# Gated attention scanned in PSUM and normalised by ScalarE, ones rows by a DMA, one power for two norms

**Trace summary.** One profiled execution on the slowest core, in us unless ns is written; L12 is line 12 of the kernel. 1 busy time (PEld: TensorE's weight loads), 2 busy tenths in 40 slices (PEclk: granted clock), 3 DMA queues, 4 the chain that ended last, 5 costly groups with the idle time before them and its releaser, 6 DMA issues. The chain is left out here.

```text
span 2971.1 us, 38266 instructions
## 1 busy us (share of the span) xinstructions
PE 2525.6 (85%) x14090; PEld 1255.4 (42%) x14196; DVE 1480.5 (50%) x3071; ACT 1140.9 (38%) x2090; POOL 420.3 (14%) x417
## 2 busy tenths in 40 slices
PE   5785476999999999995646899964899999979998
PEld 3554432344434444342534455432344444435454
DVE  6995265555555555532256211144777777711110
ACT  1114142344444444443400333313266666643332
POOL 3556331000000000001533000022000000000000
PEclk8895786899999999997667999986699999989999
DMA  1003257121211212003130000004111111000001
GB/s 38 1 0 115 66 180 230 48 73 54 76 56 59 74 55 77 25 22 91 64 99 0 0 0 0 0 17 112 38 39 60 41 45 55 15 12 0 0 0 28
DMA packets 132079, 146.22 MB, mean 49 GB/s; under 512 B 32130, under 2 KB 87263, under 8 KB 131161
## 3 DMA queue, kind: packets, MB, share of 16 engines
q1 hardware_dynamic: 126808, 139.41, 15.3%
q0 software_dynamic: 5120, 4.78, 0.5%
HBM read 98.46 MB, written 45.19 MB: 48 GB/s over the span
## 5 line engine op out<-in xcount | busy, mean ns | idle before, releaser
L1595 DVE TENSOR_REDUCE smaa_table<-bank 128x4 f32<-128x512 f32 x576 | 377.6, 688 | 359.8 <-PE bank L1577 275.3
L1661 ACT ACTIVATE smaa_probs<-bank 128x512 f32<-128x512 f32 x576 | 323.9, 597 | 513.7 <-PE bank L1651 367.3
L1595 DVE TENSOR_REDUCE smba_table<-bank 128x4 f32<-128x512 f32 x576 | 369.8, 688 | 113.7 <-PE bank L1577 85.6
L1661 ACT ACTIVATE smba_probs<-bank 128x512 f32<-128x512 f32 x576 | 315.7, 600 | 206.6 <-PE bank L1651 143.6
L1677 PE MATMUL bank<-smaa_probs,smaa_vs 128*64 128x512 f32 (+3 forms) x1536 | 319.0, 508 | 4.3
L1577 PE MATMUL bank<-smbo_ks,smbo_qs 84*128 84x512 bf16 (+2 forms) x896 | 242.4, 322 | 31.3 <-PEq L1311 20.7
L1577 PE MATMUL bank<-smao_ks,smao_qs 72*128 72x512 bf16 (+2 forms) x896 | 240.6, 319 | 10.1 <-PEq L1311 4.9
L162 DVE SCALAR_TENSOR_TENSOR ffn_act<-bank,g_s,ffn_gate 128x512 f32<-128x512 f32 x64 | 48.0, 751 | 403.2 <-ACT ffn_gate L200 383.4
L208 ACT ACTIVATE ffn_act<-bank,g_sh 128x512 f32<-128x512 f32 x128 | 87.9, 687 | 387.7 <-PE bank L263 387.7
L1648 PE MATMUL bank<-smao_qs,smao_ks 74*128 74x512 bf16 (+3 forms) x768 | 232.6, 332 | 4.3 <-DMA smao_qs<-sma_m 2.0
L1648 PE MATMUL bank<-smbo_qs,smbo_ks 86*128 86x512 bf16 (+3 forms) x768 | 230.9, 331 | 4.7 <-ACT smba_probs L1661 3.0
(11 more groups left out here) (266 smaller groups left out, 3637.5 us busy)
## 6 DMA issues: line engine op xcount, KB each, us to landing
sma_v<-smap_vout SPq DMA_DIRECT2D x8, 2048.0 KB, 8.7
smaa_vs<-sma_v SPq DMA_DIRECT2D x16, 1024.0 KB, 10.2
smaa_spread<-sma_r SPq DMA_DIRECT2D x64, 256.0 KB
smao_qs<-sma_q SPq DMA_DIRECT2D x64, 144.0 KB
smao_ks<-sma_k SPq DMA_DIRECT2D x64, 144.0 KB
smbo_qs<-smb_q SPq DMA_DIRECT2D x64, 144.0 KB
smbo_ks<-smb_k SPq DMA_DIRECT2D x64, 144.0 KB
moe_wi<-in_L_ffn_wi_dram SPq DMA_DIRECT2D x16, 256.0 KB, 6.1
```

What stands on the lines that cost most here:

```text
L1595: nc.vector.tensor_reduce(out, src, AX.X, ALU.max).then_inc(m_taken, 1)
L1661: nc.scalar.activation(probs[:, g % NPB, n * 512:(n + 1) * 512], psS[(first_unit(g) + n) % NS][:, :], ACT.Exp).then_inc(p_ready, 1)
```

**Old kernel.**

| | before |
|---|---|
| median of 3 runs | 2971.18 us (2968.95 to 2973.51) |
| profiled execution | 2972.8 us, span 2971.1 us |
| busy, share of the span | TensorE 85%, VectorE 50%, ScalarE 38%, GpSimd 14% |
| gated attention, to 240 us | VectorE busy 199.3 us, TensorE 168.6, GpSimd 108.3, ScalarE 38.1 |
| first experts, 240 to 362 us | TensorE 64.8, GpSimd 65.1, ScalarE 46.4, VectorE 42.6 |
| q, k, v of the first softmax attention, 362 to 480 us | TensorE 79.9, VectorE 66.1, ScalarE 45.7, GpSimd 40.7 |
| its scores and outputs, 480 to 1389 us | TensorE 870.6, VectorE 461.9, ScalarE 368.7, GpSimd 16.7 |

**Task.**

```python
# gated attention: H = 16 heads of DK = DV = 8
q = softmax(h @ Wq); f = softmax(h @ Wf); v = h @ Wi       # over all 128 columns
S = S * f_t[..., None] + (1 - f_t)[..., None] * v_t[..., None, :]   # scan over 1024 tokens
o_t = einsum('bhk,bhkv->bhv', q_t * DK ** -0.5, S);  y = o @ Wo

# experts, on n = layernorm(x)
tokens = layer_norm(n, gamma, beta)        # a norm of a norm, same mean, eps in both
top1 = argmax(tokens @ gate.T)             # 8 experts, at most 256 tokens each
y = n + weight * (gelu(tokens @ wi[top1]) @ wo[top1])

# softmax attention, 16 heads, causal
y = softmax(q @ k.T * scale + bias) @ v @ Wo
```

**Patch.** In gated attention VectorE no longer writes the normalised chunk: it makes the bias -mean * rstd (`shift`), and ScalarE writes the chunk with it behind the copies of the chunk before. ScalarE also makes 1 - f, from PSUM. The product with 1 - f is written back to its PSUM bank and scanned from there, and TensorE may refill a bank when the scan over it has ended, not the product. In the experts one power over 16 columns gives the factor of the first norm and the product of both, in place of a chain of two powers over 8 columns with three small operations between; the order of statistics, scales and choices on VectorE is another; ScalarE runs a one-column Gelu ahead of the experts. In the softmax attentions a 2 x 1024 tile of ones is sent by a DMA to the two rows of all 16 heads, in place of a set of the whole key tile of 128 x 16384.

```diff
--- before.py
+++ after.py
@@ -315,7 +315,7 @@
         neg, total, inv = m.sb("neg", [P, TPC, 2]), m.sb("total", [P, TPC * 2]), m.sb("inv", [P, TPC * 2])
         e = m.sb("e", [P, TPC, 2, P])
         qT, fT, kT = (m.sb(n, [P, CPB, CHUNK]) for n in ("qT", "fT", "kT"))
-        kv = m.sb("kv", [P, 2, CHUNK])
+        one, nbias = m.sb("one", [P, 1]), m.sb("nbias", [P, TPC])
         S = m.sb("S", [P, CPB, DV, CHUNK])
         qS = m.sb("qS", [P, CPB, DV, CHUNK])
         psT, psL, psV, psQ, psF, psO = banks[0], banks[1:3], banks[3:5], banks[5], banks[6], banks[7]
@@ -331,7 +331,8 @@
         soft_ready = m.sem("soft_ready")
         qf_turned = m.sem("qf_turned")
         qf_ready = m.sem("qf_ready")
-        k_ready = m.sem("k_ready")
+        one_set = m.sem("one_set")
+        nbias_ready = m.sem("nbias_ready")
         v_ready = m.sem("v_ready")
         kv_ready = m.sem("kv_ready")
         s_ready = m.sem("s_ready")
@@ -359,14 +360,16 @@
 
             @block.vector
             def _(dve):
-                dve.sem_inc(k_ready, 1)
-                dve.sem_inc(kv_ready, 2)
+                dve.sem_inc(s_ready, 2)
                 dve.sem_inc(x_ready, 1)
 
                 x = lambda k: lambda j: X[:, bass.ds(k * TPC + j, 1), :]
 
-                def normalised(k):
-                    norm_result(norm, dve, k, x(k), lambda j: h[:, j, :]).then_inc(h_ready, 1)
+                def shift(k):
+                    dve.wait_ge(norm.root, k + 1)
+                    dve.wait_ge(h_ready, k + 1)
+                    dve.scalar_tensor_tensor(nbias[:, :], norm.mv[:, :, 0], -1.0, norm.rstd[:, :], ALU.mult, ALU.mult).then_inc(nbias_ready, 1)
 
                 def maxima(k):
                     dve.wait_ge(l_ready, k + 1)
@@ -379,23 +382,19 @@
                     dve.wait_ge(e_ready, k + 2)
                     nc.vector.reciprocal(inv[:, :], total[:, :]).then_inc(inv_ready, 1)
 
-                def one_minus(k, c):
-                    dve.wait_ge(qf_ready, k + 2)
-                    nc.vector.tensor_scalar(kT[:, c, :], fT[:, c, :], -1.0, 1.0, ALU.mult, ALU.add).then_inc(k_ready, 1)
                 def scan(k, c, v):
                     n = k * DV + v
                     dve.wait_ge(v_ready, n + 1)
                     if v == 0:
-                        dve.wait_ge(k_ready, k + 2)
-                    nc.vector.tensor_tensor(kv[:, v % 2, :], psV[v % 2][:, :], kT[:, c, :], ALU.mult).then_inc(kv_ready, 1)
-                    dve.wait_ge(kv_ready, n + 3)
-                    nc.vector.tensor_tensor_scan(S[:, c, v, :], fT[:, c, :], kv[:, v % 2, :],
+                        dve.wait_ge(qf_ready, k + 2)
+                    nc.vector.tensor_tensor(psV[v % 2][:, :], psV[v % 2][:, :], kT[:, c, :], ALU.mult).then_inc(kv_ready, 1)
+                    dve.wait_ge(kv_ready, n + 1)
+                    nc.vector.tensor_tensor_scan(S[:, c, v, :], fT[:, c, :], psV[v % 2][:, :],
                                                  0.0 if c == 0 else S[:, 0, v, CHUNK - 1:CHUNK], ALU.mult, ALU.add).then_inc(s_ready, 1)
 
                 norm_statistics(norm, dve, 0, x(0))
-                normalised(0)
+                shift(0)
                 maxima(0)
                 dve.wait_ge(loaded, 16 * LOADS)
                 for v in range(DV):
@@ -403,9 +402,8 @@
                     nc.vector.tensor_copy(wir[:, v, :].rearrange("p (h k) -> p h k", k=DV),
                                           wi[:, :].rearrange("p (h v) -> p v h", v=DV)[:, v, :].unsqueeze(2).to_broadcast([P, H, DV])).then_inc(spread, 1)
                 norm_statistics(norm, dve, 1, x(1))
-                normalised(1)
+                shift(1)
                 inverse(0)
-                one_minus(0, 0)
 
                 def add_output(k):
                     dve.wait_ge(o_ready, k + 3)
@@ -424,13 +422,11 @@
                                 inverse(k + 1)
                             if v == 0 and more:
                                 norm_statistics(norm, dve, k + 2, x(k + 2))
-                            if v == 5 and more:
-                                normalised(k + 2)
+                            if v == 2 and more:
+                                shift(k + 2)
                             scan(k, c, v)
                         if c or not first:
                             add_output(k - 1)
-                        if ahead:
-                            one_minus(k + 1, 1 - c)
                 batches(dve, batch)
                 add_output(NB * CPB - 1)
 
@@ -444,10 +440,12 @@
                 def read(k, c, v):
                     if v == 0:
                         pool.wait_ge(o_ready, k + 1)
-                    pool.wait_ge(s_ready, k * DV + v + 1)
+                    pool.wait_ge(s_ready, k * DV + v + 3)
                     nc.gpsimd.tensor_tensor(qS[:, c, v, :], S[:, c, v, :], qT[:, c, :], ALU.mult).then_inc(qs_ready, 1)
 
+                pool.memset(one[:, :], 1.0).then_inc(one_set, 1)
                 norm.gpsimd(pool, 0)
+                pool.wait_ge(h_ready, 2)
                 norm.gpsimd(pool, 1)
                 soften(0)
 
@@ -456,6 +454,7 @@
                         k = b * CPB + c
                         ahead = c + 1 < CPB or more
                         if more:
+                            pool.wait_ge(h_ready, k + 3)
                             norm.gpsimd(pool, k + 2)
                         for v in range(5):
                             read(k, c, v)
@@ -469,6 +468,14 @@
             def _(act):
                 act.sem_inc(e_ready, 1)
                 act.sem_inc(qf_ready, 1)
+                act.sem_inc(h_ready, 1)
+                def normalised(k):
+                    act.wait_ge(nbias_ready, k + 1)
+                    for j in range(TPC):
+                        last = nc.scalar.activation(h[:, j, :], X[:, bass.ds(k * TPC + j, 1), :], ACT.Identity,
+                                                    bias=nbias[:, j:j + 1], scale=norm.rstd[:, j:j + 1])
+                    last.then_inc(h_ready, 1)
 
                 def front(k, c):
                     act.wait_ge(turned, k + 1)
@@ -483,9 +490,13 @@
                     last.then_inc(e_ready, 1)
                     act.wait_ge(qf_turned, k + 1)
                     nc.scalar.copy(fT[:, c, :], psF[:, :])
+                    nc.scalar.activation(kT[:, c, :], psF[:, :], ACT.Identity, bias=one[:, 0:1], scale=-1.0)
                     nc.scalar.copy(qT[:, c, :], psQ[:, :]).then_inc(qf_ready, 1)
 
+                act.wait_ge(one_set, 1)
+                normalised(0)
                 front(0, 0)
+                normalised(1)
                 act.wait_ge(loaded, 16 * LOADS)
 
                 nc.scalar.mul(wor[:, :, :], wor[:, :, :], float(np.float32(DV ** -0.5))).then_inc(spread, 1)
@@ -494,6 +505,8 @@
                     for c in range(CPB):
                         if c + 1 < CPB or more:
                             front(b * CPB + c + 1, 1 - c)
+                        if more:
+                            normalised(b * CPB + c + 2)
                 batches(act, batch)
 
             @block.tensor
@@ -501,7 +514,7 @@
                 pe.sem_inc(o_ready, 2)
 
                 def turn(k):
-                    pe.wait_ge(h_ready, k + 1)
+                    pe.wait_ge(h_ready, k + 2)
                     for j in range(TPC):
                         last = nc.tensor.transpose(psT[:, j * P:(j + 1) * P], h[:, j, :], ident[:, :])
                     last.then_inc(turned, 1)
@@ -523,7 +536,7 @@
                     last.then_inc(qf_turned, 1)
 
                 def values(k, c, v):
-                    pe.wait_ge(kv_ready, k * DV + v + 1)
+                    pe.wait_ge(s_ready, k * DV + v + 1)
                     nc.tensor.matmul(psV[v % 2][:, :], wir[:, v, :], hT[:, c, :], start=True, stop=True).then_inc(v_ready, 1)
 
                 def output(k, c, j):
@@ -563,6 +576,7 @@
 
 
 def expert_ffn(nc, res, tag, ins):
 
 
 
@@ -586,8 +600,10 @@
         marks = m.sb("marks", [P, NT])
         stats, mv = m.sb("stats", [P, NT, 6]), m.sb("mv", [P, NT, 2])
         hold = m.sb("hold", [P, 1])
-        var1, var2, rstd1, rstd2 = (m.sb(n, [P, NT]) for n in ("var1", "var2", "rstd1", "rstd2"))
-        nscale, nbias, xscale, xbias = (m.sb(n, [P, NT]) for n in ("nscale", "nbias", "xscale", "xbias"))
+        spread, root = m.sb("spread", [P, 2, NT]), m.sb("root", [P, 2, NT])
+        rstd, nscale = root[:, 0, :], root[:, 1, :]
+        nbias, xscale, xbias = (m.sb(n, [P, NT]) for n in ("nbias", "xscale", "xbias"))
+        dummy = m.sb("dummy", [P, 1])
         tT = m.sb("tT", [P, 2, CHUNK])
         countdown = m.sb("countdown", [P, NE])
         keepmask = m.sb("keepmask", [P, NE, TPC + 1])
@@ -609,7 +625,7 @@
         cleared, zeroed, blank = m.sem("cleared"), m.sem("zeroed"), m.sem("blank")
         made, marked = m.sem("made"), m.sem("marked")
         stats_ready, mv_ready = m.sem("stats_ready"), m.sem("mv_ready")
```

(42 more changed lines are left out.)

**After the run.** The kernel now needs 1.8% less time.

The changed kernel took 2916.22 us (median of 4, 2915.74 to 2918.82) against 2970.06 us (median of 4, 2967.33 to 2973.51): a ratio of 0.982, 95% interval 0.9803 to 0.9837, 53.8 us less. The time lies inside the range of the forecast and 12 us above the 2904 us at which it was put. The executions that were profiled span 2971.1 and 2914.0 us.

The account below looks back on a forecast made before the run. One engine paces each changed stage, and stages run in sequence: VectorE in gated attention, GpSimd delaying the experts' scatter and softmax attentions' start. Gains of 24 + 17 + 26 = 67 us give 2904 us, range 2886 to 2926.

Parts of the forecast that it names:

- 26 forecast: Both softmax attentions: about 14 us gained, twice, without the key tile set; late bias load gives back 1 to 2.
- late bias loads in the second attention: Second softmax attention: a late bias load gives back 1 to 2 us of the gain from dropping the set.
- 24 forecast: Gated attention, bound by VectorE: 21 + 7 us of moved operations less 4 for shift, start and borders.
- 28 us of moved operations: Gated attention: four normalisations (3.60 us, six chunks) and one-minus pass (1.13 us, seven chunks) leave VectorE, 21 + 7 us.
- a scan costs the same with its operand in PSUM: Gated attention: a 1.81 us scan now reads PSUM and frees its bank later; no gain counted for it.
- the step on the start and the chunk borders: Gated attention: ScalarE's copies, normalisation and turn end about when VectorE finishes statistics; 4 us for shift, start and borders.
- TensorE has 2.4 us: Gated attention: though scans free banks later, TensorE still has the next pair's 2.4 us to refill one.
- 17 forecast: Two expert stages: scatter starting about 8 us earlier in each, plus perhaps one more microsecond from the early Gelu.
- the forecast of about 8: Each expert stage: one power a group and earlier last statistics start the first scatter about 8 us earlier.
- the scatter would run back to back: Each expert stage: once started, the scatter runs without gaps, so its start about 8 us earlier is kept.
- The early Gelu: Each expert stage: ScalarE's early Gelu hides perhaps one more microsecond.

**Why the prediction was right, and where its steps missed.**

The forecast was 2904 us, within 2886 to 2926, from three gains of 24, 17 and 26 us; the kernel went from 2970.1 to 2916.2 us. **The main cause of the measured gain is work of GpSimd that stood in the way of others**, and its largest part is the set of a key tile. Setting a key tile of 128 x 16384, of which two rows are wanted, held GpSimd for 13.7 us at the start of both softmax attentions and kept four small normalisations of VectorE from ending for 15.6 us; without it they end in 1.8. The two stages became 14.3 and 9.3 us shorter, and with the set put back they took 120.5 and 112.4 us again, as before. Of the 57.1 us between the profiled executions, 23.6 are this, 19.6 gated attention, where freeing VectorE's scans from GpSimd's products brought 12.5 us when done alone, and 12.9 the two expert stages, where by the timelines GpSimd's powers had held up its scatter.

**Softmax attentions: 26 forecast, 23.6 measured.** The forecast was that VectorE's first normalisations end as late as they do only because of the set. That held. Mis-sized was the loss to late bias loads in the second attention, put at 1 to 2 us. The sync queue waits for GpSimd's ones before it issues the five loads; the temperature landed so late that TensorE waited 4.8 us for it. With the DMA of ones issued behind the loads, that wait fell to 0.8 us and the stage by 3.9 us.

The Trainium skill ("SBUF — State Buffer", section "Who interferes with whom") has GpSimd and VectorE share one pair of SBUF ports as an exclusive lock, and names `tensor_scalar` among the operations that can take it. The trace agrees: the four `tensor_scalar` took 15.56 us beside the set of 13.74 us and 1.77 us without it.

**Gated attention: 24 forecast, 19.6 measured, and near by luck.** The forecast took 28 us of moved operations off VectorE and gave back 4 for shift, start and borders. Three steps were wrong, one in one direction and two in the other, and they nearly cancelled.

The first was that a scan costs the same with its operand in PSUM. Before, a scan took 1.22 to 1.28 us when GpSimd was idle and a median of 1.81 us with GpSimd's product beside it; the timeline of before showed both durations side by side, and I took only the long one. The operations to be moved were stretched in the same way: four normalisations took 3.60 us in the loop and 1.12 us at the start of the stage, a 1 - f pass 1.13 or 0.40 us. With the operand in PSUM all 64 took 1.22 to 1.28 us, 24.1 us less in sum. Done alone, with nothing moved to ScalarE, the change of place took 12.5 us off the stage; taken out of the changed kernel it gave 14.6 us back, the scans going up to 2.15 us. That the place of the operand sets the duration is shown; the two sums also hold a change of TensorE's clock (9.8 of the 14.6 us lie in three chunks that ran at 0.86 in place of 1.00).

The Trainium skill ("SBUF — State Buffer", section "Who interferes with whom") also says that a VectorE instruction with two SBUF inputs contends with a GpSimd instruction that reads SBUF, and one with at most one such input outside the 2-port modes does not. By that rule the trace agrees: the scan from PSUM reads f alone as a tensor from SBUF, and its 64 durations lie within 2 ns of 1221 or 1280, though 43 of them have a GpSimd operation beside them.

The second was the step on the start and the chunk borders: by my count ScalarE's copies, its normalisation and TensorE's turn would end about when VectorE had finished its statistics. TensorE's next value product waits for a chain of 1.04 us of turned softmaxes, three copies, 1.65 us of normalisation and a turn, and VectorE waits behind it. Behind chunks at TensorE's full clock of 2.4 GHz (granted 1.00) that count nearly held, with waits of 0.6 to 0.8 us at three borders. But behind three chunks at 0.78 to 0.86 they were 1.9 to 3.8 us, 11.1 us over the seven borders against 0.8 before, and the first scan of the stage began 3.3 us later. With about 1 us of shifts that is 15 us where the forecast gave back 4.

The third was that TensorE has 2.4 us, the next pair of product and scan, to refill a bank. With the scans at 1.22 us a pair is 1.9 us, and TensorE has other products to make in between. VectorE's waits inside the chunks rose from 0.2 to 15.2 us; with the change of place done alone they were 10.0. The forecast put them at nothing. Its 28 us with the 24 of the scans, less 15 for start, borders and shift, 15 inside the chunks and 2 for products that take 0.70 us in place of 0.67, make 20 us, and 19.6 were measured. No run took away the waits for the banks alone.

With the normalisation put ahead of the copies, all of VectorE's waits for the value product fell from 35.3 to 18.2 us (those at the borders to 0.1), the stage from 221.5 to 203.3 us and the kernel to 2897.5 us. The chain alone is not worth 18 us, as far as can be told: chunks at granted 1.00 in both runs became 1 us shorter each, and 13.3 us lie in three chunks whose clock rose. Whether the chain had held their clock down was not separated.

The table holds the parts, each a kernel that ran, gated attention in us:

| | operand in SBUF | operand in PSUM |
|---|---|---|
| before | 241.1 | 228.6 |
| normalisation and 1 - f on ScalarE, behind its copies | 236.1 | 221.5 (the change) |
| the same, normalisation ahead of its copies | 221.6 | 203.3 |

In the kernel before (241.1) TensorE refills a bank when its product has ended, in all others when its scan has. The differences hold TensorE's clock too, which changed from kernel to kernel in most chunks. The moved operations, put at 24 us, brought 5.0 with the chain in place and 19.5 without it. Both compare kernels with both operands in SBUF.

**Experts: 17 forecast, 12.9 measured.** The first scatter did start 7.5 us earlier in the stage (16.6 us into it, not 24.1), as one power of 2.90 us replaced two of 1.64 and 1.67 us with three small operations, and the last statistics moved forward. That was the forecast of about 8; it is read from the timelines, and no run took either part back alone. What missed is that the scatter would run back to back. With an earlier start it caught up with the slots: those of the third chunk were placed behind the choice of the fourth, which itself waited 2.88 us for its logits, and GpSimd idled 1.92 us. With the slots placed ahead of that choice the wait was gone, and from the first scatter to the load behind the last it took 41.9 us and not 43.6. The profile had put the wait down to a norm of ScalarE; the edit shows that it was the slots.

The early Gelu was put at perhaps one us, and it brought nothing that can be seen. The table load of 1.28 us had been hidden behind TensorE: the Gelu started 2.23 us after the operation ahead of it with the load in between and 2.24 us without it. The part from the load of the rows to the load of the results did fall, from 44.66 to 44.05 us in the first stage and from 44.14 to 42.25 in the second. But with the old expert code, in the run with only the change to PSUM, it took 42.24 and 44.46 us, and with the new code it took anything from 42.0 to 44.3 us. So some 2.5 of the 12.9 us are a variation that no run explains, and they came by luck.

**What to carry to other kernels.**

- Read the spread of an operation's durations, not its mean. A scan that takes either 1.22 or 1.81 us had a neighbour on another engine here, and moving one operand out of SBUF, done alone, brought more (12.5 us) than the moved operations did with that operand in SBUF (5.0).
- When work moves to an idle engine, its place in that engine's order decides what it brings: put ahead of a wait for something late it cost little here, behind that wait it joined the chain (19.5 us gained against 5.0, the clock included).
- Behind a barrier, the first operations of each engine are a chain of their own: a wait put ahead of small loads, or a large set on GpSimd beside VectorE's first work, was paid almost in full here (14.3 us for a set of 13.7, 3.9 us for a wait of 4.8).
- Look at the granted clock of each chunk before a difference is put down to an edit. Here 9.8 of 14.6 us and 13.3 of 18.2 us lay in chunks whose clock had changed with it.

**What the runs showed of the hardware that was not expected.**

- A multiply-and-add scan over 512 float32 columns takes 1.22 us from SBUF and PSUM alike when nothing interferes (1.28 with its start value in S), and up to 2.15 us with both inputs in SBUF and a GpSimd product beside it. GpSimd's own product takes 1.27 us beside most scans of either kind; at most it took 1.28 us in the changed kernel and 2.19 us in the kernel before.
- GpSimd's power takes 1.01 us for 4 columns, 1.64 for 8 and 2.90 for 16: an estimate from these rows is 0.16 us a column above 0.4.
- Setting 2 x 1024 bf16 elements takes GpSimd 0.94 us and 128 x 16384 takes it 13.74 us: 16 times the length of a partition took 14.6 times as long, on 64 times as many partitions.
